# Expert weights of a graph-attention and mixture-of-experts kernel in transfers of 4 MB instead of 2 MB

**Trace summary.** One profiled execution on the slowest core, in us unless ns is written; L12 is line 12 of the kernel. 1 busy time (PEld: TensorE's weight loads), 2 busy tenths in 40 slices (PEclk: granted clock), 3 DMA queues, 4 the chain that ended last, 5 costly groups with the idle time before them and its releaser, 6 DMA issues.

```text
span 731.1 us, 7598 instructions
## 1 busy us (share of the span) xinstructions
PE 499.5 (68%) x3266; PEld 206.6 (28%) x3266; DVE 92.2 (13%) x220; ACT 47.7 (7%) x108; POOL 5.9 (1%) x20
## 2 busy tenths in 40 slices
PE   0999999789665756656666557655556566665665
PEld 0999987423111311121112111211112111211121
DVE  3473061520000000000000000000000000000000
ACT  1211122100000000000000000000000000000000
POOL 1100000000000000000000000000000000000000
PEclk9999999899978778797788887998989987988798
DMA  8948999899999999999999999999999999999995
GB/s 336 421 191 325 425 427 429 352 388 413 428 429 427 429 430 429 427 427 427 428 430 430 430 427 428 428 427 429 430 430 430 427 427 428 427 429 430 430 430 222
DMA packets 23256, 298.95 MB, mean 409 GB/s; under 512 B 2964, under 2 KB 2964, under 8 KB 3270
## 3 DMA queue, kind: packets, MB, share of 16 engines
q1 hardware_dynamic: 22800, 298.59, 96.6%
q10 hardware_dynamic: 408, 0.09, 0.1%
q0 software_dynamic: 32, 0.04, 0.0%
HBM read 298.32 MB, written 0.39 MB: 409 GB/s over the span
## 4 chain that ended last, share of the span: by engine, by line
DMA 69%; PE 27%; issue 2%; DVE 1%; POOL 0%; ACT 0%; DVEq 0%; SPq 0%; POOLq 0%
DMA ring<-in_w 69%; PE bank L701 10%; PE bank L856 7%; PE bank L712 4%; PE bank L827 2%; PE bank L847 1%; PE bank L810 1%; PE bank L720 0%; PE bank L765 0%; PE bank L783 0%; PE bank L746 0%; PE bank L799 0%; PE bank L732 0%; DVE x_s L676 0%; PE bank L773 0%
## 5 line engine op out<-in xcount | busy, mean ns | idle before, releaser
L827 PE MATMUL bank<-ring,xT 128*32 128x512 f32 x1008 | 158.7, 764 | 100.4 <-DMA ring<-in_w 100.0
L856 PE MATMUL bank<-ring,koT 128*32 128x512 f32 x1024 | 149.7, 714 | 82.9 <-DMA ring<-in_w 76.5
L827 PEld LDWEIGHTS bank<-ring,xT 128*32 128x32 f32 x1008 | 31.3, 128 | 222.7 <-DMA ring<-in_w 158.5
L856 PEld LDWEIGHTS bank<-ring,koT 128*32 128x32 f32 x1024 | 30.0, 118 | 182.3 <-DMA ring<-in_w 120.9
L847 PE MATMUL bank<-x_s,sc 128*96 128x512 f32 x64 | 41.2, 730 | 12.9 <-DVE x_s L676 12.9
L701 PE MATMUL bank<-xT,ring 128*128 128x96 f32 x384 | 46.8, 285 | 0.6 <-ACT xT L350 0.6
L665 DVE COPY koT<-bank 128x512 f32<-128x512 f32 x16 | 11.1, 691 | 283.0 <-PE bank L835 283.0
L701 PEld LDWEIGHTS bank<-xT,ring 128*128 128x128 f32 x384 | 45.9, 201 | 2.1 <-issue 1.1
L676 DVE COPY x_s<-bank 128x512 f32<-128x512 f32 x16 | 11.1, 692 | 239.6 <-PE bank L856 239.6
L392 ACT ACTIVATE qvT<-bank 128x512 f32<-128x512 f32 x16 | 9.6, 597 | 414.0 <-PE bank L827 414.0
L847 PEld LDWEIGHTS bank<-x_s,sc 128*96 128x96 f32 x64 | 9.2, 188 | 50.8 <-DVE x_s L676 31.6
(11 more groups left out here) (171 smaller groups left out, 167.6 us busy)
## 6 DMA issues: line engine op xcount, KB each, us to landing
ring<-in_w SPq DMA_DIRECT2D x127, 2048.0 KB, 36.1
ring<-in_gnn_w SPq DMA_DIRECT2D x28, 1024.0 KB, 19.8
heads<-in_w SPq DMA_DIRECT2D x1, 2048.0 KB, 14.1
x_s<-in_x SPq DMA_DIRECT2D x1, 384.0 KB, 5.0
out<-x SPq DMA_DIRECT2D x2, 192.0 KB, 2.1
cols_i<-in_cols POOLq DMA_DIRECT2D x1, 37.1 KB, 7.6
gate_w<-in_gate ACTq DMA_DIRECT2D x1, 32.0 KB, 12.1
ring<-in_rows ACTq DMA_DIRECT2D x1, 24.8 KB
```

The costliest lines, as they stand in the source:

```text
L827: last = mm(ps_h[SLOTS * j:SLOTS * (j + 1), :], xg[:, k, :], w[:, HALF * j:HALF * (j + 1)], start=(k == 0), stop=(k == W1C - 1))
L856: last = mm(ps_y[d][SLOTS * j:SLOTS * (j + 1), :], h_T[:, P * c + SLOTS * j:P * c + SLOTS * (j + 1)], w[:, j, :], start=(c == 0), stop=(c ...
```

**Starting point.**

- time, median of 3 runs: 733.49 us (733.29 to 733.63)
- the profiled execution: its own time, its span: 732.87 us, 731.1 us
- PE busy: 499.5 us (68%)
- DVE, ACT busy: 92.2, 47.7 us
- DMA, mean over the span: 409 GB/s, 298.95 MB in 23256 packets
- weight transfers of the experts: 128 of 2048 KB, median 36.1 us from issue to landing

**Computes.**

```
x = x + gnn(layernorm(x))                     # 96 x 1024; seven 1024 x 1024 matrices
z = layernorm(x)
top_v, top_i = top_k(z @ gate_w.T, 2);  gates = softmax(top_v)
for e in range(8):
    h = relu(z @ w1[e].T)                     # w1[e]: 4096 x 1024
    y = h @ w2[e].T                           # w2[e]: 1024 x 4096
    out += combine[..., e] * y
return x + out
```

**Change tried.** The weights are laid out in memory in groups of four chunks, so that a row of a group is 32 KB. Job 0 still loads pairs, with rows of 16 KB, cut out of those groups. From job 1 on a transfer is a group: 4 MB into four slots, issued when all four are free, with one semaphore per group, and TensorE waits for a group at its first chunk.

```diff
+GROUP = 4
...
+        group_in = [sem(f"group_in{s}") for s in range(RING // GROUP)]
...
             def expert_pair(expert, c, s):
 
                 u, r = c // RING, c % RING
-                src = w1_d[expert, u, r // 2] if r < W1C else w2_d[expert, u, (r - W1C) // 2]
+                w, q = (w1_d, r) if r < W1C else (w2_d, r - W1C)
+                src = w[expert, u, q // GROUP, :, CHUNK * (q % GROUP):CHUNK * (q % GROUP + 2)]
                 sp_.dma_start(slot(s, 2), src).then_inc(ring_in[s // 2], 16)
...
-            for c in range(0, PER_JOB, 2):
-                before = SLOTS_ALL + c if c < AGAIN else c if c < RING else PER_JOB + c - RING
-                sp_.wait_ge(chunk_used, before + 2)
-                expert_pair(1, c, c % RING)
+            def expert_group(expert, c):
+
+                u, r = c // RING, c % RING
+                src = w1_d[expert, u, r // GROUP] if r < W1C else w2_d[expert, u, (r - W1C) // GROUP]
+                sp_.dma_start(slot(r, GROUP), src).then_inc(group_in[r // GROUP], 16)
+
+            for c in range(0, PER_JOB, GROUP):
+                last = c + GROUP - 1
+                before = SLOTS_ALL + last if last < AGAIN else last if last < RING else PER_JOB + last - RING
+                if c < AGAIN:
+                    before = max(before, SLOTS_ALL + min(last, AGAIN - 1))
+                sp_.wait_ge(chunk_used, before + 1)
+                expert_group(1, c)
             with sp_.Fori(2, E) as e:
-                for c in range(0, PER_JOB, 2):
-                    sp_.wait_ge(chunk_used, e * PER_JOB + (c - RING + 2))
-                    expert_pair(e, c, c % RING)
+                for c in range(0, PER_JOB, GROUP):
+                    sp_.wait_ge(chunk_used, e * PER_JOB + (c - RING + GROUP))
+                    expert_group(e, c)
...
+            def arrived(job, n, r, slots, landed):
+
+                if isinstance(job, int):
+                    if r % 2 == 0:
+                        pe.wait_ge(ring_in[slots[r] // 2], landed[r])
+                elif r % GROUP == 0:
+                    pe.wait_ge(group_in[r // GROUP], n * 16 - 16)
+
             def unit(job, u, slots, landed):
...
                 for k in range(W1C):
-                    if k % 2 == 0:
-                        pe.wait_ge(ring_in[slots[k] // 2], landed[k])
+                    arrived(job, n, k, slots, landed)
...
                 for i in range(W2C):
                     d, c = i // CT, i % CT
-                    if i % 2 == 0:
-                        pe.wait_ge(ring_in[slots[W1C + i] // 2], landed[W1C + i])
+                    arrived(job, n, W1C + i, slots, landed)
...
-def _pair_layout(w):
+def _group_layout(w):
 
     e, u, c, p, n = w.shape
-    return w.reshape(e, u, c // 2, 2, p, n).transpose(0, 1, 2, 4, 3, 5).reshape(e, u, c // 2, p, 2 * n)
+    return w.reshape(e, u, c // GROUP, GROUP, p, n).transpose(0, 1, 2, 4, 3, 5).reshape(e, u, c // GROUP, p, GROUP * n)
```

More of the change, by code:

```diff
@@ L291, in _ @@
                     e = sp_.value_load(table[0:1, bass.ds(job - (E - 1), 1)], min_val=0, max_val=E - 1)
-                    for c in range(0, PER_JOB, 2):
-                        sp_.wait_ge(chunk_used, job * PER_JOB + (c - RING + 2))
-                        expert_pair(e, c, c % RING)
+                    for c in range(0, PER_JOB, GROUP):
+                        sp_.wait_ge(chunk_used, job * PER_JOB + (c - RING + GROUP))
+                        expert_group(e, c)
             for d in range(2):
@@ L875, in _ @@
                     n = job * UNITS + u
-                    unit(job, u, range(RING), [n * 16 + (16 if c < AGAIN else 0) for c in range(RING)])
+                    unit(job, u, range(RING), None)
 def _col_layout(w):
     return w.T.reshape(KT, P, GC, CW).transpose(2, 1, 0, 3).reshape(GC, P, CHUNK)
-def _pair_layout(w):
+def _group_layout(w):
     e, u, c, p, n = w.shape
-    return w.reshape(e, u, c // 2, 2, p, n).transpose(0, 1, 2, 4, 3, 5).reshape(e, u, c // 2, p, 2 * n)
+    return w.reshape(e, u, c // GROUP, GROUP, p, n).transpose(0, 1, 2, 4, 3, 5).reshape(e, u, c // GROUP, p, GROUP * n)
 def _layout(a):
@@ L908, in _layout @@
         "gate": w["L0_ffn_gate_w"].T.reshape(KT, P, E).transpose(1, 0, 2).reshape(P, KT * E),
-        "w1": _pair_layout(w1.reshape(E, UNITS, W1C, P, CHUNK)),
-        "w2": _pair_layout(w2.reshape(E, UNITS, W2C, P, CHUNK)),
+        "w1": _group_layout(w1.reshape(E, UNITS, W1C, P, CHUNK)),
+        "w2": _group_layout(w2.reshape(E, UNITS, W2C, P, CHUNK)),
     }
```

**Outcome.** The kernel now needs 0.68% more time.

| | before | after |
|---|---|---|
| time, median (6 runs each) | 734.04 us (733.29 to 735.46) | 738.67 us (737.08 to 740.29) |
| ratio after to before | | 1.0068, 95% interval 1.0054 to 1.0081 |
| the profiled execution: its own time, its span | 732.87 us, 731.1 us | 738.27 us, 736.5 us |
| q1, the weights' queue | 22800 packets | 14736 packets |

A forecast was written before the change was run, and what follows sets the result against it. The prediction took expert weights, through DMA engines never free from 200 to 700 us, to bound the kernel. It summed 733.5 - 2.4 + 4.0 + 3.0 = 738.1 us, 8 in 10 between 734.8 and 741.0.

The forecast's parts named there:

- all three terms: Longer rows on jobs one to seven -2.4 us, empty queue at the start of job one +4.0, the end +3.0.
- The DMA queue runs dry once: Start of job one: first transfer waits for 26 used chunks instead of 24, queue empty about 4.0 us, +4.0 us.
- More work stands behind the last landing: Kernel's end: the pair before the last (1.9 us) and first scatter (1.1 us) also wait for the last landing, +3.0 us.
- Rows of 32 KB move more bytes per second: Weight transfers of jobs one to seven: 32 KB rows gain about 0.45% on 549 us, -2.4 us.
- a cost per row: Weight transfers: some 5 to 6 ns per row on a DMA engine don't scale with row size.
- The sum: Whole kernel: 733.5 - 2.4 + 4.0 + 3.0 = 738.1 us.
- the two losses: Empty queue at the start of job one, +4.0 us, and more work after the last landing, +3.0 us.
- no new wait would appear in between: Elsewhere three groups, some 29 us of transfers, stay queued while a group is used up in 5 us.
- The way to the other side: Weight transfers: 32 KB rows run 1.5% faster, 434 GB/s, giving 8.1 us, ending at 732.4 us; chance of faster 0.05.

**Why the forecast of a slower kernel was right, and what its terms missed.**

The measured outcome, 0.68% slower (738.67 us beside 734.04), has two causes of about equal weight, both from the coarser step of four chunks, and a gain from longer rows that covers less than half of them. The direction and both causes were forecast; all three terms were forecast too small.

**The DMA queue runs dry once, at the start of job 1.** This was forecast, with 4.0 us, from the place of chunk 26 behind the transposes and the gather. The trace of the changed kernel shows 7 GB/s from 172.7 to 177.5 us, where the kernel before has 396: a hole of 4.9 us until the first group flows. Loading only this one group as two pairs, the first issued at 24 used chunks instead of 26, took 0.56% (4.1 us) off. In the kernel before, chunk 24 is done at 170.9 us, 1.6 us before the queue is through, and that margin is all there is. The size missed by 0.9 us: the group was issued when chunk 26 was used, as forecast, but the profiled execution has TensorE 0.8 us later here than the one before (its W2 matmuls start at 175.02 us beside 174.19), while the transfers in flight end at almost the same moment (172.7 us beside 172.5). That is scatter of single executions rather than a cost of the change: in three more traces with the same wait for chunk 26 these matmuls start at 173.61, 173.93 and 176.78 us.

**More work stands behind the last landing.** Forecast with 3.0 us; the stretch from the last landing to the end grew from 7.6 to 12.0 us, 4.4 us. Loading the last group of each job as two pairs and waiting for each took 0.54% (4.0 us) off, though the hole was still there. The term was mis-sized by the clock: the forecast costed the two added chunks at 1.9 us, but TensorE idled 5.96 us ahead of this group, where it idled 0.3 to 3.0 us ahead of each of the last three pairs of the kernel before. The granted clock after that wait is 0.55 of full speed, so the two chunks took 3.44 us. The kernel before shows the same slowing, and the forecast had read one row of it: after 2.97 us idle two chunks took 2.74 us, and the scatter behind them 1.94 us instead of 1.10. The forecast took the fast value for both added pieces. The profiled execution was even a mild case: in three more traces that end with the same wait for four chunks the two chunks took 3.64 us, the scatter 1.5 to 1.6, and the stretch from the last landing to the end 12.6 to 12.7 us. No run took the clock away and left the work there, so the 1.5 us of the clock are read from these rows alone. The Trainium skill says, on the page "TensorE: Matmul & The Clock Gate", in "Part 1: The HAM clock gate", that the slow clock is the default state and that activity releases it; this trace agrees: the 16 matmuls took 3.44 us after the idle time, and 16 like them 1.92 us right behind the scatter, at a granted clock of 1.00.

**Rows of 32 KB move more bytes per second.** In the profile a row is one packet of one DMA engine. The gain was forecast with 0.45%, 2.4 us; it was 0.8% (428.4 to 431.9 GB/s), 4.1 us between the start of job 1's transfers and the last landing. With the same 4 MB transfers made of rows of 16 KB the rate was 428 GB/s again and the kernel 0.65% slower than with long rows; with two transfers of 2 MB for each group it was 429 GB/s and 0.66%. So the mechanism, a cost per row, was right and the cost too small: 5 to 6 ns had been worked out from 424 and 428 GB/s, and the first is the rate of 8 KB rows over only 10 us of the graph layer. In the seven traces of this case that stretch shows 421 to 425 GB/s, and the same working with these gives anything from 5 to 11 ns. From the byte counts of the long stretch, a row of 16 KB takes 16,384 B / (428.4 / 16 GB/s) = 611.9 ns of an engine and one of 32 KB 32,768 / (431.9 / 16) = 1213.9 ns, so 2 x 611.9 - 1213.9 = 9.9 ns do not scale (9 to 11, as the stretch is cut 10 us longer or shorter at each end).

By the Trainium skill, "DMA: Bandwidth & Descriptors", "Where 436 GB/s comes from", the ports to the SBUF allow 435.2 GB/s. By that figure a row of 16 KB would take 602.4 ns, an estimate; the measured rows take 9.5 ns more at 16 KB and 9.2 at 32 KB, which agrees, within the 1 ns or so that the rates leave open, with one fixed cost for each row.

**The sum** came out closer than its terms because the misses cancelled, which is luck: the two losses were forecast at 7.0 us and the traces show 9.3, the gain at 2.4 and they show 4.1. The net was 4.6 us in the forecast; it was 5.0 us by the ratio, 4.6 by the medians and 5.4 between the two profiled executions. That no new wait would appear in between held: from 200 to 700 us the DMA engines are busy all the time (share 1.00), although TensorE's waits for weights went from 83 of 2.0 us on average to 51 of 3.5. The way to the other side, a rate 1.5% higher, did not happen, since about twice the 9.9 ns would be needed for it. But the gain is there: with the first group of job 1 and the last group of each job loaded as pairs, in one kernel, both losses are gone and it took 729.86 us beside 733.97, 0.56% less than before (0.34 to 0.78%).

**What to carry to other kernels.**

Where the DMA queue bounds a kernel, as here, a coarser transfer is paid at the two ends and not in the middle: the first one that has to wait for buffer space, where the consumer may be behind, and the last one, behind which all its work stands. Look in the trace for how long the queue still has work at the moment each refill is issued; a margin of 1.6 us did not bear a wait for one more pair, which came 5 us later. Use the long rows in the steady part and short steps at both ends.

**What the runs showed of the hardware.**

Rows of 32 KB moved 431.9 GB/s and rows of 16 KB 428 to 429, in 51 transfers in 500 us as in 100 or so; a cost of some 10 ns per row of a DMA engine still counts when a row takes 612 ns. A longer wait costs TensorE more than the wait: after 1.91 us idle 16 matmuls took 1.92 us, after 2.97 us 2.74, after 5.96 us 3.44 at a granted clock of 0.55. In the middle of the kernel that cost nothing (the mean granted clock from 200 to 700 us was 0.82 and the DMA engines were never free); at its end it was about 1.5 us.
